# A GRU scan with a ternary projection: biases spread by a VectorE transpose, zero matmuls ahead of the first products, first loads in halves

## The diff under test

The bias row's one-partition load becomes a load of a [128, 12] tile, in which partition 32j+p holds elements 12p to 12p+11 of block j's 384 biases. VectorE transposes it with each column repeated 32 times, so that each element reaches all 32 partitions of its block, and a strided copy puts the elements in order. The one-row matmuls go, all six gate banks get their flags at once, and the flags between the input products of steps 0 and 1 go. `WARM` becomes 2, and a further zero matmul of 128 columns stands ahead of the wait for half 1 of `wi`. x's first group and `wh_z` are loaded in halves, the latter one on each queue; the sync queue no longer waits for half 0 of `wi`; `h0` is now loaded ahead of the biases.

```diff
@@ -50,8 +50,7 @@
 PREPARE = 2
 ROUNDS = (T - FLAG_STEP - 1) // RING
 BIASES = 2 * GATES * BW
-WARM = 1
-BIAS_BANK = 1, 1
+WARM = 2
 
 
 def gru_projection_kernel(nc, xT, x_rows, h0, w_ih, w_hh, w_hz, gate_biases, w_out, b_out, y_rows):
@@ -89,7 +88,9 @@
         states = sb("states", [P, BW, 2])
         hT_init = sb("hT_init", [P, HALVES, B])
         hT = sb("hT", [P, HALVES, RING, B])
-        bias_row = ctx.enter_context(nc.sbuf_tensor("bias_row", [1, BLOCKS * BIASES], F32))
+
+        bias_cols = sb("bias_cols", [P, BIASES // B])
+        bias_turned = sb("bias_turned", [P, BIASES // B, B])
         biases = sb("biases", [P, 2, GATES, BW])
         gate_bias = sb("gate_bias", [P, GATES, BW])
 
@@ -111,8 +112,6 @@
         ps_gates = [g[:, :, 0:2 * BW] for g in ps_all]
         ps_sums = [g[:, :, 1::2] for g in ps_gates]
         ps_r, ps_z, ps_n = ([g[:, k, :] for g in ps_sums] for k in range(GATES))
-
-        ps_biases = ps_all[BIAS_BANK[0]][:, BIAS_BANK[1], 2 * BW:]
         ps_in = pb("ps_in")[:, 0:GATES * BW]
         ps_y = pb("ps_y")[:, 0:D]
 
@@ -120,12 +119,12 @@
         s_res = [sem(f"s_res{i}") for i in range(2)]
         s_wi = [sem(f"s_wi{c}") for c in range(HALVES)]
         s_wh = [sem(f"s_wh{c}") for c in range(HALVES)]
-        s_wz = sem("s_wz")
+        s_wz = [sem(f"s_wz{c}") for c in range(HALVES)]
         s_wo = sem("s_wo")
         s_h0 = sem("s_h0")
         s_bias = sem("s_bias")
-        s_biasp = sem("s_biasp")
-        s_spread = sem("s_spread")
+        s_xb = sem("s_xb")
+        s_turned = sem("s_turned")
         s_obias = sem("s_obias")
         s_last_in = sem("s_last_in")
         s_last_res = sem("s_last_res")
@@ -181,11 +180,16 @@
             def store(g, slot):
                 sp.dma_start(y_rows[bass.ds(g * P, P), :], y[:, slot, :]).then_inc(s_stored, 16)
 
-            load_x(0, 0)
+            def load_first_x(part, signal):
+                steps = slice(part * GROUP // 2, (part + 1) * GROUP // 2)
+                sp.dma_start(x_in[:, steps, :, :].rearrange("p t c b -> p (t c b)"),
+                             xT[:, part * GROUP // 2 * BW:(part + 1) * GROUP // 2 * BW]).then_inc(signal, 16)
+
+            load_first_x(0, s_x[0])
             sp.dma_start(wi[:, 0].rearrange("p j n -> p (j n)"), w_ih[:, 0, :]).then_inc(s_wi[0], 16)
             sp.dma_start(wh[:, 0].rearrange("p j n -> p (j n)"), w_hh[:, 0, :]).then_inc(s_wh[0], 16)
-
-            sp.wait_ge(s_wi[0], 16)
+            sp.dma_start(wh_z[:, 0].rearrange("p j n -> p (j n)"), w_hz[:, 0, :]).then_inc(s_wz[0], 16)
+            load_first_x(1, s_xb)
             sp.dma_start(wt[:, :, :], w_out).then_inc(s_wo, 16)
             load_x(1, 1)
             sp.dma_start(out_bias[:, :], b_out.to_broadcast([P, D])).then_inc(s_obias, 16)
@@ -222,11 +226,11 @@
         @block.scalar
         def _(act):
 
-            act.dma_start(bias_row[:, :], gate_biases.rearrange("j a n -> a (j n)")).then_inc(s_bias, 16)
             act.dma_start(h_init[:, :], h0).then_inc(s_h0, 16)
+            act.dma_start(bias_cols[:, :], gate_biases.rearrange("j a (p k) -> (j a p) k", p=B)).then_inc(s_bias, 16)
             act.dma_start(wi[:, 1].rearrange("p j n -> p (j n)"), w_ih[:, 1, :]).then_inc(s_wi[1], 16)
             act.dma_start(wh[:, 1].rearrange("p j n -> p (j n)"), w_hh[:, 1, :]).then_inc(s_wh[1], 16)
-            act.dma_start(wh_z[:, :].rearrange("p c j n -> p c (j n)"), w_hz).then_inc(s_wz, 16)
+            act.dma_start(wh_z[:, 1].rearrange("p j n -> p (j n)"), w_hz[:, 1, :]).then_inc(s_wz[1], 16)
             act.wait_ge(s_const, 1)
 
             act.activation(table[:, :], zeros[:, 0:1], ACT.Sigmoid)
@@ -286,12 +290,16 @@
                 return done
 
             def input_product(t, s, rounds):
-                if s % GROUP == 0:
+                if peeled(t, GROUP // 2):
+                    pe.wait_ge(s_xb, 16)
+                elif s % GROUP == 0:
                     pe.wait_ge(s_x[s // GROUP % 2], 16 * (rounds + 1))
                 if not known_below(t, 2):
                     pe.wait_ge(s_inputs, t)
                 for c in range(HALVES):
                     if known_below(t, 1):
+                        if c == HALVES - 1:
+                            keep_warm(P)
                         pe.wait_ge(s_wi[c], 16)
                     done = tiles(input_bank(t), x_in[:, s % RING, c, :], wi[:, c], 0, GATES * BW,
                                  start=c == 0, stop=c == 1, seeded=False)
@@ -310,9 +318,9 @@
                 for c in range(HALVES):
                     done = tiles(ps_n[s % 2], old[:, c], wh[:, c], 0, BW)
                 done.then_inc(s_rn, 1)
-                if known_below(t, 1):
-                    pe.wait_ge(s_wz, 16)
                 for c in range(HALVES):
+                    if known_below(t, 1):
+                        pe.wait_ge(s_wz[c], 16)
                     done = tiles(ps_z[s % 2], old[:, c], wh_z[:, c], 0, BW)
                 done.then_inc(s_zp, 1)
 
@@ -362,32 +370,17 @@
                     if c == HALVES - 1:
                         done.then_inc(s_yp, 1)
 
-            def spread_biases():
-
-                for j in range(BLOCKS):
-                    done = pe.matmul(ps_biases[j * B:(j + 1) * B, :], ones[0:1, 0:B],
-                                     bias_row[0:1, j * BIASES:(j + 1) * BIASES], start=True, stop=True,
-                                     tile_position=(0, j * B), skip_group_check=True)
-                done.then_inc(s_biasp, 1)
-
-            def keep_warm():
-
-                pe.matmul(ps_y, zeros[:, 0:P], zeros[:, :], start=True, stop=True, skip_group_check=True)
+            def keep_warm(columns=D):
+
+                pe.matmul(ps_y[:, 0:columns], zeros[:, 0:P], zeros[:, 0:columns], start=True, stop=True, skip_group_check=True)
 
             pe.wait_ge(s_const, 1)
-            for i, gates in enumerate(ps_gates):
+            for gates in ps_gates:
                 for k in range(GATES):
-                    if (i, k) != BIAS_BANK:
-                        set_flags(gates[:, k, :])
-            pe.wait_ge(s_const, 2)
-            pe.wait_ge(s_bias, 16)
-            spread_biases()
+                    set_flags(gates[:, k, :])
             for _ in range(WARM):
                 keep_warm()
             input_product(0, 0, 0)
-
-            pe.wait_ge(s_spread, 1)
-            set_flags(ps_gates[BIAS_BANK[0]][:, BIAS_BANK[1], :])
             input_product(1, 1, 0)
 
             for t in range(FLAG_STEP + 1):
@@ -485,9 +478,14 @@
             dve.memset(ones[:, :], 1.0).then_inc(s_const, 1)
             dve.memset(factors[:, :, 0], 0.0).then_inc(s_const, 1)
 
-            dve.wait_ge(s_biasp, 1)
-            dve.tensor_copy(biases[:, :, :, :].rearrange("p i g e -> p (i g e)"), ps_biases).then_inc(s_spread, 1)
-            dve.wait_ge(s_spread, 1)
+
+            dve.wait_ge(s_bias, 16)
+            dve.transpose(bias_turned[:, :, :].rearrange("p k e -> p (k e)"),
+                          bias_cols[:, :].unsqueeze(2).to_broadcast([P, BIASES // B, B])).then_inc(s_turned, 1)
+            dve.wait_ge(s_turned, 1)
+            dve.tensor_copy(biases[:, :, :, :].rearrange("p i g e -> p (i g e)").rearrange("p (e k) -> p e k", e=B),
+                            bias_turned[:, :, :].rearrange("p k e -> p e k")).then_inc(s_turned, 1)
+            dve.wait_ge(s_turned, 2)
             dve.tensor_tensor(gate_bias[:, 1:3, :], biases[:, 0, 1:3, :], biases[:, 1, 1:3, :], ALU.add).then_inc(s_gbias, 1)
             dve.tensor_copy(gate_bias[:, 0, :], biases[:, 0, 0, :]).then_inc(s_gbias, 1)
             for i in range(2):
```

## What the kernel has to compute

```python
def cell(h, x):
    gi = x @ W_ih + b_ih
    gh = h @ W_hh + b_hh
    i_r, i_z, i_n = jnp.split(gi, 3, axis=-1)
    h_r, h_z, h_n = jnp.split(gh, 3, axis=-1)
    r = sigmoid(i_r + h_r); z = sigmoid(i_z + h_z)
    n = tanh(i_n + r * h_n)
    h_new = (1.0 - z) * n + z * h
    return h_new, h_new
_, hs = jax.lax.scan(cell, cond_2048, swapaxes(x, 0, 1))
scale = mean(abs(weight))
w_t = clip(round(weight / (scale + 1e-10)), -1.0, 1.0)
w_ste = weight + (w_t * scale - weight)
out = x + einsum('bsi,oi->bso', swapaxes(hs, 0, 1), w_ste) + bias
```

## The kernel as it stood

| what | value |
|---|---|
| device time, median of 3 (range) | 83.19 us (83.1 to 83.86) |
| the profiled execution: its own time / its span | 83.53 us / 81.6 us |
| busy PE / DVE / ACT | 67.6 / 61.2 / 38.0 us |
| half 0 of `wi`: issued, issue to landing | 1.22, 3.8 us |
| half 1 of `wi`: issued, issue to landing | 1.71, 5.4 us |
| half 0 / half 1 of `wh`, landed | 6.9 / 7.6 us |
| `bias_row` spread on TensorE; copied out on VectorE | 3.62 to 5.12; 5.19 to 5.75 us |
| last of the other small bias copies and `hT_init` transposes | ends at 6.73 us |
| DMA while the weights land (4 to 8 us) | 374 to 405 GB/s |

### Profiler output for the unedited kernel

The page is one execution under the profiler, slowest core; times in us unless marked ns, Lnnn a source line. Parts: engine busy times, 40 slices in busy tenths (PEclk is TensorE's granted clock), DMA queues, the critical chain, the costliest instruction groups (busy, mean ns, idle before and its releaser), DMA issues.

```text
span 81.6 us, 5188 instructions
## 1 busy us (share of the span) xinstructions
PE 67.6 (83%) x2130; PEld 44.9 (55%) x2130; DVE 61.2 (75%) x319; ACT 38.0 (47%) x172; POOL 0.2 (0%) x4
## 2 busy tenths in 40 slices
PE   4999978978997799679977997799878997797640
PEld 4722656656565466456555664566556655565510
DVE  2043187999997789888898889788988797779760
ACT  0420175555456445644465556555564446444600
POOL 0000000000000000000000000000000000000000
PEclk9999999999999999999999999999999999999999
DMA  0899300400025000500051005000422001100202
GB/s 23 205 384 402 97 8 0 137 0 12 0 77 155 5 8 11 183 8 0 0 160 37 0 0 164 29 0 0 124 74 59 0 13 66 57 0 8 68 2 63
DMA packets 4986, 5.38 MB, mean 66 GB/s; under 512 B 1037, under 2 KB 4205, under 8 KB 4974
## 3 DMA queue, kind: packets, MB, share of 16 engines
q1 hardware_dynamic: 4396, 4.26, 17.2%
q10 hardware_dynamic: 578, 0.96, 3.2%
HBM read 4.17 MB, written 1.05 MB: 64 GB/s over the span
## 4 chain that ended last, share of the span: by engine, by line
PE 45%; DVE 35%; DMA 7%; ACT 5%; issue 3%; ACTq 1%
PE ps_gates L284 23%; DVE n_pre L435 11%; PE ps_in L284 11%; PE ps_y L321 9%; DVE states L449 9%; DMA wi<-w_ih 7%; DVE addends L442 6%; ACT inputs L243 5%; DVE hT L452 4%; PE ps_y L284 2%; DVE inputs L417 2%; DVE wt L482 1%; DVE w_delta L479 1%; DVE w_ternary L474 1%; PE ps_gates L334 1%
## 5 line engine op out<-in xcount | busy, mean ns | idle before, releaser
L284 PE MATMUL ps_gates<-wh,hT 128*32 128x64 f32 x992 | 21.3, 224 | 9.6 <-DVE hT L452 9.2
L284 PEld LDWEIGHTS ps_gates<-wh,hT 128*32 128x32 f32 x992 | 16.1, 109 | 20.5 <-DVE hT L452 17.8
L284 PE MATMUL ps_in<-wi,x_in 128*32 128x192 f32 x496 | 26.7, 332 | 0.1
L435 DVE TENSOR_TENSOR_SCAN n_pre<-ps_gates,inputs 128x64 f32<-128x64 f32 x64 | 15.1, 277 | 9.5 <-ACT inputs L243 8.3
L243 ACT ACTIVATE inputs<-ps_gates 128x64 f32<-128x64 f32 x32 | 7.4, 233 | 24.8 <-PE ps_gates L284 24.8
L284 PEld LDWEIGHTS ps_in<-wi,x_in 128*32 128x32 f32 x496 | 13.7, 111 | 3.4 <-DMA wi<-w_ih 0.8
L449 DVE TENSOR_TENSOR_SCAN states<-factors,addends 128x64 f32<-128x64 f32 x64 | 15.2, 279 | 0.0
L248 ACT ACTIVATE addends<-n_pre 128x32 f32<-128x32 f32 x64 | 13.3, 233 | 0.6 <-DVE n_pre L435 0.4
L236 ACT ACTIVATE ps_gates<-inputs 128x192 f32<-128x192 f32 x32 | 10.8, 337 | 4.2 <-PE ps_gates L334 4.2
L284 PE MATMUL ps_gates<-wh_z,hT 128*32 128x64 f32 x496 | 12.6, 219 | 0.0
L417 DVE TENSOR_TENSOR inputs<-ps_in,gate_bias 128x192 f32<-128x192 f32 x31 | 10.6, 341 | 1.4 <-PE ps_in L284 1.4
(11 more groups left out here) (45 smaller groups left out, 21.0 us busy)
## 6 DMA issues: line engine op xcount, KB each, us to landing
x_in<-xT SPq DMA_DIRECT2D x8, 128.0 KB, 2.5
x_res<-x_rows SPq DMA_DIRECT2D x8, 128.0 KB, 2.3
y_rows<-y SPq DMA_DIRECT2D x7, 128.0 KB
wi<-w_ih SPq DMA_DIRECT2D x1, 384.0 KB, 3.8
wi<-w_ih ACTq DMA_DIRECT2D x1, 384.0 KB, 5.4
wh<-w_hh SPq DMA_DIRECT2D x1, 256.0 KB, 5.2
wh<-w_hh ACTq DMA_DIRECT2D x1, 256.0 KB, 5.4
wh_z<-w_hz ACTq DMA_DIRECT2D x1, 256.0 KB, 5.6
```

The lines of the kernel that those rows point to most:

```text
L284: done = pe.matmul(bank[j * B:(j + 1) * B, :], stationary, w[:, j, c0:c1], start=start, stop=stop, tile_position=(0, j * B), skip_group_ch ...
L435: dve.tensor_tensor_scan(n_pre[:, half, :].rearrange("p e k -> p (e k)"), ps_gates[s % 2][:, GATES - 1, c * BW:(c + 1) * BW], inputs[:, s ...
```

## Timing with the edit

New time over old: 1.0286, so slower.

| | median us | range | executions |
|---|---|---|---|
| kernel before, timed together | 83.53 | 83.1 to 84.44 | 4 |
| changed kernel | 85.72 | 85.04 to 86.22 | 4 |

The ratio is 1.0286 (95% interval 1.0227 to 1.0345): 2.2 us slower at the medians. Medians here are of all executions; ratios leave out those over 1.5% above their kernel's fastest, which count as disturbed. The profiled execution of the changed kernel took 86.22 us with a span of 84.0 us, where before the span was 81.6 us.

What follows compares the result with a forecast made beforehand. The start was taken as bound by half 1 of wi landing at 7.15 us, then TensorE alone. Flags (0.73 us) plus 0.4 and 0.6 us on the products gave about 1.75 us; 1.4 us likeliest, so 81.8 us, range 81.1 to 82.9.

Steps and rivals of the forecast that it cites:

- simply starts earlier or later: Scan behind the first 10 us: a chain of steps whose start moves, the change acting only on those first 10 us.
- The gain at the start: First 10 us: likeliest gain 1.4 us, between 1.75 us with the clock already high and about 1.0 us with a late clock.
- The late flags: TensorE's start, between the input products of steps 0 and 1: 0.73 us of flags removed from the path.
- the two input products at the high clock: Input products of steps 0 and 1: a further 0.4 us and 0.6 us gained if the clock is already high.
- The extra zeros: TensorE before half 1 of wi: at the low clock they end at 7.8 us, 0.65 us past the landing; otherwise hidden.
- The loads and VectorE: Start: wi still lands about 7.1 us, earlier w_out may cost 0.1 or 0.2 us; VectorE ends near 7.5 us.
- The strongest way to the slower side: Start: bias pieces and earlier w_out delay half 1 of wi over 0.6 us, clock low until 10 us: 83.8 us.

## Afterwards

### Why the prediction was wrong

**The main cause.** The changed kernel was slower because TensorE ran out of instructions in the scan's first ten steps: in the profiled execution it stood idle for 2.83 us in four gaps, each at a border between two 16 KB blocks of its instructions, because the DMA of the next block had started 2.2 to 3.0 us behind the previous border. In the kernel before it starts 0.95 to 1.37 us behind, and no gap follows. With eight instructions of already satisfied waits added among the changed kernel's first zero matmuls, which move every later instruction by 8 of 256 and leave all its work as it is, its profiled execution had no such gap and it took 82.44 us (81.98 to 83.14), beside 84.16 us (82.53 to 85.28) unedited and 83.48 us for the kernel before. With the two wide zero matmuls made as four of half the width, also 8 instructions more, it took 82.47 us in another set. The kernel before, moved by 8 the other way, had 0.84 us of the same gaps in its profiled execution. So the gaps are shown as the loss; why the fetches were so late is not.

**The prediction said that the change acts only on the first 10 us and that the scan behind them "simply starts earlier or later".** This step failed. The scan took 69.77 us from the end of step 0 where before it took 66.20 us. The change makes nine float32 matmuls at the start out of eleven (spreading, flags and zeros), so TensorE's stream up to step 1 is 8 instructions shorter, and I never counted it. The loads, the biases and the clock, to which the prediction gave all its doubts, had no part in the loss: all three act on the start, which was 1.19 us shorter.

**The gain at the start, 1.4 us, between 1.0 and 1.75.** Right. Step 0 ended 1.19 us earlier in the profiled execution, 1.22 and 1.71 us earlier in the two later ones of the same kernel, and 1.95 us in the one with eight instructions of waits. With the gaps away, the change is worth 1.04 us (ratio 0.9903, 0.9861 to 0.9945), less than 1.4 but on the forecast side.

**The late flags, 0.73 us off the path, and the two input products at the high clock.** Right: the products took 0.51 us and 0.83 us, where I had half of 0.86 us and 0.82 us.

**The extra zeros reach past the landing of half 1 of `wi`.** Right, with the size that I gave for a low clock: it landed at 6.74 us and the zeros let TensorE go at 7.34 us, 0.60 us later (forecast 0.65). But the clock rose in time for both products behind them, so the change paid the one and still had the other.

**The loads and VectorE.** `wi` landed at 6.74 us and not later, though `w_out` was issued at 3.12 us; VectorE was done with biases and `hT_init` by 5.94 us, well ahead of my 7.5 us, because the biases landed at 3.85 us. The strongest way to the slower side that I named, a delayed `wi` with a low clock until 10 us, did not occur.

**What stays open.** The place of the borders shifts the odds, it doesn't fix the outcome. The same unedited kernel took 85.04 to 86.22 us in one set of executions, 82.13 to 84.57 in a second and 82.53 to 85.28 in a third; in the first set's profile the fetches behind all of the first four borders were late, in the others' two.

The second and the third set ran on different chips (that of the first isn't on record), and the changed kernel was timed only once beside the same kernel moved by 8. There the medians differ by 1.7 us and ten of its twelve executions were longer than all twelve of the moved one, but its five shortest have a median of 83.17 us, only 0.7 us above.

Four profiled executions have late fetches at these borders (over 2.2 us behind), ten in all, and a gap of 0.2 us or more followed each. In nine of the ten the packet started 1.02 to 1.15 us behind the end of a wait of TensorE's queue (eight times for ScalarE's seeding, once for hT), which fits a request that is held while the queue sleeps; that is read from traces, and no run tested it alone. It leaves much unexplained: at the first four borders of all traces eleven more fetches started 1.57 to 2.06 us behind, without a gap, and only two of them 1.04 and 1.05 us behind the end of a wait. My simple rule for which places are harmful (a wait 40 to 85 instructions ahead) didn't hold: the border only 41 ahead was fine in two of three traces of that kernel. Whether the chip or the loading makes the difference between the sets isn't known.

### What to carry to other kernels

Where an edit at the start of a tightly paced kernel makes it slower, look for gaps called "issue" in the middle of an engine's run of matmuls, count the instructions between them, and look for the packets of the instruction queue: a gap every 256 is code loading, and adding or removing a few instructions ahead, timed beside the unedited kernel, tests it. Count float32 matmuls as four, and price an edit by its body and its head apart (end of step 0, end of the last step), since a gain in the one can hide a loss in the other. Time such a kernel in more than one set of executions before keeping or dropping a change: this one was 2.9% slower in one set, 1.5% faster in the next and within noise in a third (0.9953, 0.9895 to 1.001).

### What the runs showed of the hardware

- TensorE's next block of instructions needed, from the border, 0.4 to 3.0 us until its packet started, 0.9 to 1.6 us for the packet, and, where TensorE waited for it, 1.2 to 1.6 us more. In the kernel before, the scan goes through a block in 4.1 to 4.5 us. A delay of 1.1 us fits into that; at the first four borders 2.06 us still went without a gap (in a block of 4.70 us, with eight instructions of waits added), and 2.24 us and more didn't.
- The loop body of 1,078 instructions (from one branch record to the next in the kernel before) was fetched once: in the changed kernel queue q8 moved nothing from the packet that ends at 37.3 us to the one that starts at 73.4 us, while the loop ran twice more.
- In the kernel before, TensorE was occupied from 1.19 to about 7.1 us and still at the lower clock at 8.7 us; 1.5 us of that were one-row matmuls. With full-height zeros in their place the products ran at the higher level from 7.3 us, or from 5.7 us in the kernel with the zeros in fours.
- A satisfied wait isn't free behind queued matmuls: in the kernel with 44 such instructions they follow one another every 0.11 us, two waits in each, and nine of them between two zero matmuls stretched the distance of these from 0.43 to 0.97 us.
